# Cross-attention with a routed feed-forward layer: K projected three batches ahead, and the cutting of the expert weights freed from the shift chain

### What does this kernel compute?

```python
def attention(x1, x2):                       # x1 [8,100,256] normalised, x2 [8,361,256]
    Q = split_heads(x1 @ Wq + bq); K = split_heads(x2 @ Wk + bk); V = split_heads(x2 @ Wv + bv)
    attn = softmax(einsum("bhqd,bhkd->bhqk", Q, K) / sqrt(16))
    return merge(einsum("bhqk,bhkd->bhqd", attn, V)) @ Wo + bo

x = x + attention(layernorm(x), ctx)
h = layernorm(x).reshape(800, 256)
scores = softmax(h @ router_w)
sel = top_k(scores + expert_bias, 2)         # gates are the unbiased scores
x = x + swiglu(h, sw1, sw2, sw3) + sum_k(score_k * swiglu(h, w1[sel_k], w2[sel_k], w3[sel_k]))
```

### What was edited?

K of a batch is projected one iteration earlier (three batches ahead), K of batch 2 ahead of the loop; a third DRAM buffer holds its pieces. SP issues the first half of a stack load ahead of the next store, and context loads one batch earlier. V of the last batch moves from iteration 6 to iteration 5, and iteration 5 projects no K. `cut_weights` waits for its weights alone.

```diff
-        k_dram = [... for i in range(2)]
+        k_dram = [... for i in range(3)]
...
-                sp.dma_start(k_dram[b.odd][m]...
+                sp.dma_start(k_dram[b.n % 3][m]...
...
             sp.dma_start(eb_row[:, :], expert_bias.partition_broadcast(SQ)).then_inc(d_late, 16)
+            load_ctx(at(2))
             sp.wait_ge(s_kones, 6)
             store_k(at(0), 0)
             store_q(0, 0)
@@
             stack_k(at(0), 0)
             stack_q_parts(0)
             stack_k(at(0), 1)
-            load_ctx(at(2))
             store_k(at(1), 0)
             store_k(at(1), 1)
             stack_k(at(1), 0)
             stack_k(at(1), 1)
+            store_k(at(2), 0)
+            store_k(at(2), 1)
             for m in range(KC):
                 store_q(1, m)
+            load_ctx(at(3))
 
             def iteration(i, weights):
                 if i.n == 0:
                     stack_q_parts(1)
-                store_k(i.plus(2), 0)
+                if i.n + 4 < B:
+                    load_ctx(i.plus(4))
+                stack_k(i.plus(2), 0)
                 if i.n + 3 < B:
-                    load_ctx(i.plus(3))
-                store_k(i.plus(2), 1)
+                    for m in range(KC):
+                        store_k(i.plus(3), m)
                 load_weights(weights)
-                stack_k(i.plus(2), 0)
                 stack_k(i.plus(2), 1)
@@ POOL
             def cut_weights(e, shifts=0):
                 gp.wait_ge(d_w[e], 48)
                 for n, (upper, lower, raw) in enumerate(weight_parts(e)):
                     wait_count(gp, s_mp, shifts + n if shifts else 0)
...
-            split_k(at(3))
-            cut_weights(E, KC * 2 + 1)
-            split_k(at(4))
-            cut_weights(0, KC * 3 + 1)
-            split_k(at(5))
-            rstd_of(3, LN2[0])
-            cut_weights(1, KC * 4 + 1)
-            split_k(at(6))
-            cut_weights(2, KC * 5 + 1)
-            split_k(at(7))
-            rstd_of(4, LN2[1])
-            cut_weights(3, KC * 6 + 1)
-            cut_weights(4, KC * 7 + 1)
+            for n in range(5):
+                split_k(at(n))
+            cut_weights(E)
+            split_k(at(5))
+            cut_weights(0)
+            split_k(at(6))
+            rstd_of(3, LN2[0])
+            cut_weights(1)
+            split_k(at(7))
+            cut_weights(2)
+            rstd_of(4, LN2[1])
+            cut_weights(3)
+            cut_weights(4)
@@ ScalarE
             query(1)
+            ctx_hi(at(2))
+            for m in range(KC):
+                evacuate_k(at(2), m)
...
                 if project:
-                    ctx_hi(i.plus(2))
+                    ctx_hi(i.plus(3))
...
                         for m in range(KC):
-                            evacuate_k(i.plus(2), m)
+                            evacuate_k(i.plus(3), m)
@@ TensorE
             def project_k(b, m):
                 if m == 0:
                     pe.wait_ge(s_ct_lo, KC * (b.n + 1))
-                wait_count(pe, s_v_ev, 2 * b.n - 1 + m)
+                wait_count(pe, s_v_ev, 1 + m if b.n == 1 else 2 * b.n - 3 + m)
+                if b.n == 2:
+                    pe.wait_ge(s_k_ev, KC + m + 1)
@@ project_v
                     if t == 0:
-                        pe.wait_ge(s_k_ev, KC * (b.n + 1))
+                        pe.wait_ge(s_k_ev, KC * min(b.n + 2, B) if b.n else KC)
@@
             query(1)
+            ctx_transposes(at(2))
+            for m in range(KC):
+                project_k(at(2), m)
             project_v(at(1), [0])
@@ iteration
                 if project:
-                    ctx_transposes(i.plus(2))
+                    ctx_transposes(i.plus(3))
...
                         if project:
-                            project_k(i.plus(2), 0)
+                            project_k(i.plus(3), 0)
...
-            iteration(at(B - 3), ahead=0)
-            iteration(at(B - 2), project=False, ahead=1)
+            iteration(at(B - 3), project=False)
+            iteration(at(B - 2), project=False, ahead=0)
             iteration(at(B - 1), project=False, maxima=False, ahead=0)
@@ VectorE
             cut_query(1)
+            ctx_lo(at(2))
             maxima_and_shifts(at(0), banks=first_max_banks)
 
             def iteration(i, project=True, maxima=True, before=True):
                 if project:
-                    ctx_lo(i.plus(2))
+                    ctx_lo(i.plus(3))
...
-            iteration(at(B - 3))
+            iteration(at(B - 3), project=False)
```

More of the change, by code:

```diff
@@ L259, in xattn_ffn @@
         y_dram = nc.dram_tensor("expert_rows", [NT * TOPK, D], F32, kind="Internal").ap()
-        k_dram = [nc.dram_tensor(f"k_parts{i}", [KC, HM, HD, PARTS, SK], BF16, kind="Internal").ap() for i in range(2)]
+        k_dram = [nc.dram_tensor(f"k_parts{i}", [KC, HM, HD, PARTS, SK], BF16, kind="Internal").ap() for i in range(3)]
         bank = [ctx.enter_context(nc.psum_tensor(f"bank{i}", [P, BANK], F32)) for i in range(8)]
@@ L451, in store_k @@
                 sp.wait_ge(s_kp, KC * b.n + m + 1)
-                sp.dma_start(k_dram[b.odd][m].rearrange("h d k t -> (h d) k t"), kp[:, m, :, :]).then_inc(d_k[m], 16)
+                sp.dma_start(k_dram[b.n % 3][m].rearrange("h d k t -> (h d) k t"), kp[:, m, :, :]).then_inc(d_k[m], 16)
             def stack_k(b, m):
@@ L463, in stack_k @@
                     sp.dma_start(kst[b.odd][first:first + parts * HD, m * HM:(m + 1) * HM, 0:SK],
-                                 k_dram[b.odd][m][:, :, 0:parts, :].rearrange("h d k t -> (d k) h t")
+                                 k_dram[b.n % 3][m][:, :, 0:parts, :].rearrange("h d k t -> (d k) h t")
                                  ).then_inc(d_kst[b.odd][m], 16)
@@ L638, in cut_weights @@
                 ins.then_inc(s_w, 1)
-            split_k(at(0))
-            split_k(at(1))
-            split_k(at(2))
-            split_k(at(3))
-            cut_weights(E, KC * 2 + 1)
-            split_k(at(4))
-            cut_weights(0, KC * 3 + 1)
+            for n in range(5):
+                split_k(at(n))
+            cut_weights(E)
             split_k(at(5))
+            cut_weights(0)
+            split_k(at(6))
             rstd_of(3, LN2[0])
-            cut_weights(1, KC * 4 + 1)
-            split_k(at(6))
-            cut_weights(2, KC * 5 + 1)
+            cut_weights(1)
             split_k(at(7))
+            cut_weights(2)
             rstd_of(4, LN2[1])
-            cut_weights(3, KC * 6 + 1)
-            cut_weights(4, KC * 7 + 1)
+            cut_weights(3)
+            cut_weights(4)
             rstd_of(5, LN2[2])
@@ L815, in _ @@
             query(1)
+            ctx_hi(at(2))
+            for m in range(KC):
+                evacuate_k(at(2), m)
             def iteration(i, project=True, maxima=True, before=True):
                 if project:
-                    ctx_hi(i.plus(2))
-                if not project and maxima:
+                    ctx_hi(i.plus(3))
+                if i.n == B - 2:
                     xn2_hi(0)
@@ L823, in iteration @@
                     evacuate_sums(i.plus(-1))
-                if project:
+                if maxima:
                     evacuate_v(i.plus(1))
-                if not maxima:
-                    evacuate_v(i)
                 for g in range(G):
@@ L831, in iteration @@
                         for m in range(KC):
-                            evacuate_k(i.plus(2), m)
[L833 to L837, removed]
+                            evacuate_k(i.plus(3), m)
+                    if g == 0 and i.n == B - 2:
+                        logits_transposed(0)
+                    if g == 0 and not maxima:
+                        xn2_hi(1)
                     if g == 1 and before:
@@ L848, in _ @@
             act.activation(rw_part[0][:, :, :], rw_sb[:, :, :], ACT.Copy).then_inc(s_rw_hi, 1)
-            for n in range(1, B - 2):
+            for n in range(1, B - 3):
                 iteration(at(n))
+            iteration(at(B - 3), project=False)
             iteration(at(B - 2), project=False)
@@ L884, in ctx_transposes @@
                 pe.wait_ge(d_cx[b.odd], 32 * (b.pair + 1))
-                wait_count(pe, s_m_rd, H * (b.n - 1))
+                wait_count(pe, s_m_rd, H * (b.n - 2))
                 for c in range(KC):
@@ L1085, in maximum @@
                         if maxima and max_banks[h] not in max_banks[:h] and max_banks[h] == 7:
-                            pe.wait_ge(s_k_ev, KC * (i.n + 3) if project else KC * B)
+                            if project:
+                                pe.wait_ge(s_k_ev, KC * (i.n + 4))
+                            else:
+                                pe.wait_ge(s_v_ev, 2 * (i.n + 2))
                         if maxima:
@@ L1096, in iteration @@
                         if project:
-                            pe.wait_ge(s_ct_lo, KC * (i.n + 3))
-                        if not project and maxima:
+                            pe.wait_ge(s_ct_lo, KC * (i.n + 4))
```

(20 more changed lines are left out.)

### What did one profiled run look like?

How to read it: one execution, slowest core, us unless ns; L and a number is a source line. 1 busy time by engine, 2 the same in 40 slices (tenths; PEclk the granted TensorE clock), 3 DMA queues, 4 the chain that set the end, 5 groups by cost and what they waited for, 6 DMA issues and landing times.

```text
span 324.7 us, 6423 instructions
## 1 busy us (share of the span) xinstructions
PE 239.8 (74%) x2262; PEld 190.4 (59%) x2262; DVE 196.1 (60%) x548; ACT 142.9 (44%) x326; POOL 135.5 (42%) x147
## 2 busy tenths in 40 slices
PE   0297458955798979969796896866617999999960
PEld 0186235744777768767674675643515888888740
DVE  4857356641365855747757477287872556655576
ACT  1255202834265765456644455343503455545310
POOL 8972300400163653626537217302027377774200
PEclk9999957997599997989979699798755999999995
DMA  6607999799469492974917922130003232340053
GB/s 148 188 34 186 166 200 138 156 200 243 60 185 192 118 220 53 240 117 128 222 25 208 182 89 97 27 110 1 13 1 97 51 97 83 84 102 19 18 184 104
DMA packets 41063, 38.86 MB, mean 120 GB/s; under 512 B 4363, under 2 KB 37143, under 8 KB 41032
## 3 DMA queue, kind: packets, MB, share of 16 engines
q1 hardware_dynamic: 39112, 34.19, 48.7%
q0 software_dynamic: 1920, 4.27, 4.7%
HBM read 29.50 MB, written 9.92 MB: 121 GB/s over the span
## 4 chain that ended last, share of the span: by engine, by line
PE 43%; DVE 20%; DMA 19%; SPq 7%; issue 5%; POOL 3%; ACT 2%; POOLq 0%; ACTq 0%; DVEq 0%
PE bank L1216 12%; DMA kst<-k_parts 7%; DMA k_parts<-kp 5%; PE bank L898 5%; PE bank L1239 4%; DMA q_parts<-qp 3%; PE bank L927 3%; DVE negm L1347 3%; SPq L478 3%; DMA x_all<-in_x_dram 3%; PE bank L952 3%; SPq L463 3%; PE bank L944 2%; PE bank L975 2%; PE bank L1243 2%
## 5 line engine op out<-in xcount | busy, mean ns | idle before, releaser
L1347 DVE TENSOR_REDUCE negm<-bank 100x1 f32<-100x361 f32 x128 | 63.0, 528 | 55.0 <-PE bank L927 54.8
L738 ACT ACTIVATE probs<-bank 128x400 f32<-128x400 f32 x96 | 45.6, 510 | 19.4 <-PE bank L944 18.1
L927 PE MATMUL bank<-kst,qst 115*100 115x361 bf16 x128 | 38.3, 352 | 20.6 <-DMA kst<-k_parts 7.6
L619 POOL TENSOR_TENSOR kr<-kf,kp 128x361 f32<-128x361 f32 x16 | 14.0, 873 | 79.4 <-ACT kp L714 79.4
L944 PE MATMUL bank<-qst,kst 115*128 115x100 bf16 x384 | 32.7, 215 | 3.0 <-ACT qst L730 2.7
L1216 PE MATMUL bank<-w_experts,xTb 128*128 x120 | 33.4, 417 | 0.4 <-issue 0.4
L663 POOL DMA_INDIRECT xg<-xn_rows,row_in x20 | 21.5, 1077 | 22.7 <-DVE row_in L1566 16.9
L927 PEld LDWEIGHTS bank<-kst,qst 115*100 115x100 bf16 x128 | 15.6, 137 | 26.0 <-issue 18.1
L944 PEld LDWEIGHTS bank<-qst,kst 115*128 115x128 bf16 x384 | 23.7, 101 | 11.8 <-ACT qst L730 4.3
L898 PE MATMUL bank<-ct_part,wkv_part 128*128 128x362 f32 x96 | 26.7, 440 | 4.6 <-DVE wkv_part L1397 3.8
L1573 DVE TENSOR_TENSOR hid<-bank,sil 128x256 f32<-128x256 f32 (+1 forms) x28 | 11.9, 425 | 25.6 <-ACT sil L778 25.4
(11 more groups left out here) (180 smaller groups left out, 474.0 us busy)
## 6 DMA issues: line engine op xcount, KB each, us to landing
kst<-k_parts SPq DMA_DIRECT2D x32, 270.8 KB, 6.9
w_experts_raw<-in_L_ffn_w_dram SPq DMA_DIRECT2D x24, 256.0 KB, 3.8
k_parts<-kp SPq DMA_DIRECT2D x16, 270.8 KB, 3.2
qst<-q_parts SPq DMA_DIRECT2D x14, 200.0 KB, 7.0
cx<-in_ctx_dram SPq DMA_DIRECT2D x8, 256.0 KB, 4.7
yb<-expert_rows SPq DMA_DIRECT2D x8, 200.0 KB
kst<-k_parts SPq DMA_DIRECT2D x16, 90.2 KB, 7.9
q_parts<-qp SPq DMA_DIRECT2D x4, 300.0 KB, 5.4
```

The source lines that it names most:

```text
L619: gp.tensor_tensor(kr[:, m, :], kf[:, m, :], kp[:, m, 0, :], ALU.subtract).then_inc(s_gp, 1)
L738: act.activation(probs[g % 2][:, c, :], s_bank[c][:, 0:GQ], ACT.Exp, scale=SCALE).then_inc(s_exp, 1)
L927: pe.matmul(bank[banks[h]][0:SQ, 0:SK], queries(b, 0, ROWS, h), kst[b.odd][0:ROWS, h, 0:SK], start=True, stop=True).then_inc(s_m_mm, 1)
L1347: ve.tensor_reduce(negm[:, h:h + 1, 0], bank[banks[h]][0:SQ, 0:SK], AX_X, ALU.max, negate=True).then_inc(s_m_rd, 1)
```

### How long did it take before?

| | |
|---|---|
| time of the profiled execution, its span | 326.48 us, 324.7 us |
| mean granted TensorE clock | 0.883 of full |
| busy: TensorE, VectorE, ScalarE, POOL | 239.8, 196.1, 142.9, 135.5 us |
| TensorE busy in 20-us stretches from 80 to 200 us | 16.37, 17.50, 17.00, 17.27, 13.52, 18.17 us |
| share of the 16 DMA engines from 20, 40 and 60 us on, 20 us each | 0.78, 1.05, 0.98 |
| first maxima of iterations 1 to 4 (start) | 83.08, 103.33, 122.03, 142.37 us |
| router and rows (200 to 246 us), experts' blocks (246 us on) | not touched by the change |

### What was expected?

From 83 us on, the prediction took a lap (K projected, cut, stored, stacked) and TensorE itself to bound the kernel in turn. Its terms, +1.5 - 3.1 - 4 = -5.6 us, gave about 325 us, range 319.5 to 331.

### Faster or slower?

The kernel now needs 1.9% more time.

The changed kernel took 335.84 us (median of 4 runs, 334.37 to 336.85) against 331.03 us beside it: 1.019 times as long, 95% interval 1.013 to 1.024. The span of its profiled execution is 334.6 us against 324.7 us, the mean granted clock of TensorE 0.864 against 0.883.

The account below looks back on a forecast made before the run.

Parts of the forecast that it names:

- The freed pieces: Weight pieces on POOL running beside the shift chain: named only within the slower case, as slowing the chain, without a figure.
- the prediction's slower side: Maxima 11 us late, rows' wait eating the 4 us, and weight pieces slowing the shift chain: about 334 us; slower 0.16.
- a later start: Ahead of the loop, in the slower case: the first maxima begin 11 us late instead of 7.
- a wait for rows: Batch 6 waits for VectorE's rows, within 7.0 us of waits; in the slower case this eats the 4 us gain.
- the loop's start: Maxima 7 us later and a context wait use up the 8.2 us gained around iteration 0: net 1.5 us lost.
- Three later laps: Laps after the first: TensorE's waits for the stack of K go, gaining 3.1 us.
- the stack's waits: TensorE waits 6.7 us for K's stack: 3.63 us in iteration 1, 3.1 us in two later iterations; all expected to go.
- Iterations 5 and 6: Iteration 5 projects no K (5.2 us), iteration 6 no V (three times 0.90 us); counted as 4 us gained.
- The store of K: Ahead of the loop: batch 1's store, perhaps 2 us sooner than 49.28 us, holds batch 2's K; maxima at about 50.5 us.

### Why was the prediction wrong?

The forecast was 325 us, faster; the kernel took 335.8 us, slower. The main cause of the loss is the second part of the change: weight pieces on POOL, no longer kept behind the shift chain (the four short operations by which VectorE cuts the row maxima in three), run beside short operations of VectorE and hold them, up to 2.3 us each, until an instruction of POOL ends. With the waits for the shift chains put back, and K still one batch further ahead, the kernel took 314.6 us, 21 us less than the changed kernel and 16 us less than the kernel before. With only these waits taken from the kernel before, it took 338.2 us against 330.9 us.

The spans of the profiled executions, from each iteration's first shift transpose on TensorE to the next (a lap), in us. The profiled execution of the kernel before was among its fastest, so the spans put K further ahead at 12.2 us where the medians put it at 16.3:

| | before | changed | K ahead, waits back | changed, smaller pieces |
|---|---|---|---|---|
| start to iteration 0's | 66.91 | 77.71 | 76.89 | 78.27 |
| from there to iteration 4's (four laps) | 87.28 | 80.84 | 67.89 | 69.14 |
| to iteration 5's | 20.75 | 24.58 | 19.37 | 18.94 |
| to iteration 6's | 19.06 | 22.77 | 19.20 | 18.17 |
| to the end | 130.7 | 128.7 | 129.2 | 128.1 |
| span | 324.7 | 334.6 | 312.5 | 312.6 |

- **The freed pieces were given no price.** The prediction named them only within its way to the slower side, without a figure, and its sum left them out. This is the step that failed: they are worth 334.6 - 312.5 = 22.1 us of span, 13.0 us in the four laps, 5.2 and 3.6 us in iterations 5 and 6. The changed kernel's trace shows an operation of eight elements a partition that took 2.06 us and ended with POOL's subtraction, where it had taken 0.16 us. With POOL's instructions cut to 256 columns the longest such hold fell to 0.58 us and the kernel took 314.0 us, so what counts is the length of POOL's single instruction, not the amount of its work (POOL was busy 143.2 us there, 134.3 us in the changed kernel). That the prediction's slower side, 334 us, came close to the measured time is luck: 4 us of it were a later start and 4 us a wait for rows, which leaves about 1 us for the pieces.
- **The kernel before already showed a hold.** One row of VectorE and one of POOL from it:

```profile
159.19 1.07 DVE L1321 TENSOR_SCALAR var_eps<-mv 100x2 f32<-100x2 f32 x1
```

```profile
158.96 1.27 POOL L637 TENSOR_TENSOR w_experts<-w_experts_raw,w_experts 128x512 fp32r<-128x512 f32 x1
```

  An operation of two elements a partition lasted 1.07 us, until POOL's piece ended (160.23 us). In that kernel POOL also stood waiting for the shift chains, 25.1 us with the experts' weights and 3.8 us with the shared expert's, so the pieces would move as soon as these waits went.
- **The Trainium skill has the rule.** Its page "SBUF — State Buffer", section "Who interferes with whom", says that VectorE and GpSimd share one pair of SBUF ports as an exclusive lock for a whole instruction, that a VectorE operation with two SBUF inputs contends with a GpSimd instruction that reads SBUF, and that the later one blocks. By that rule the chain's last operation, with two SBUF inputs, waits for POOL's subtraction while a reduction from PSUM does not; the trace agrees (2.06 us, and 0.52 us unchanged). Operations with one input were held too (the 1.07 us above, and a cast of 1.69 us in the changed kernel); a rule for two inputs doesn't cover them, and no run here separates what holds them.
- **A hold can cost more than its length.** In the changed kernel TensorE's granted clock is down after each hold in a lap: 0.57 over the 3.8 us that follow an idle time of 2.59 us, and 0.50, its lower level of 1.2 GHz, from 172 to 176 us, behind the wait of 5.44 us. TensorE is busy 17.3 us in such a lap, 15.8 us in a lap at full granted clock. With the waits back all four laps show a granted clock of 1.00 and take 16.8 to 17.4 us. It doesn't always fall: with the wait put back for one expert's weights alone (327.3 us), two of four such waits, of 2.59 and 2.58 us, were followed by a granted clock of 1.00 and two, of 2.60 and 3.26 us, by 0.50. What decides is open.
- **K further ahead was mis-sized, in the right direction.** The sum gave it 5.6 us; in the spans it is 324.7 - 312.5 = 12.2 us. That is a second error, of size. Of its terms: the loop's start was forecast to lose 1.5 us net; iteration 0's shift transpose came 10.0 us later, but the first lap fell from 28.92 to 16.91 us, a net gain of 2.0 us. Three later laps were to gain 3.1 us, the sum of the stack's waits in two of them; they gained 7.4 us (17.75, 20.30 and 20.31 us became 16.82, 17.35 and 16.81 us). The prediction left out a wait of 1.98 us in the middle of one of them, which the profile put down to no engine and not to the stack. It also left out the clock: over the 3.8 us behind this wait and behind the stack's of 2.02 us the granted clock was 0.57 and 0.59, and TensorE was busy 17.3 us in each of these two laps where it is busy 15.8 us now. Iterations 5 and 6 were to gain 4 us and gained 1.2 us. What lies behind iteration 6's first shift transpose gained the last 1.5 us.
- **The store of K did hold the start, as forecast.** TensorE waited 7.26 us for K of batch 2 to leave its bank, and the maxima began at 52.70 us; 50.5 us was forecast, 43.56 us was before. The store of K of batch 1 landed at 49.93 us in the changed kernel (49.28 us before), not the 2 us sooner that were assumed.

### What carries over to other kernels?

When a change lifts an ordering wait from a GpSimd job, read from the trace which short VectorE operations will then run beside it, and give each one on the critical path the length of GpSimd's longest single instruction as a price; several operations of one chain can each pay it. If the job needn't be ordered for its data, keep the wait or cut its instructions short: sub-pieces of 256 columns did here as well as the wait, with no order to maintain. And before busy time is taken as a floor for a lap, look at the granted clock of the same stretch.

### What was not expected of the hardware?

A VectorE operation that takes 0.16 us alone lasted up to 2.33 us beside a weight piece, float32 and int32 alike (a bitwise AND of 100 by 16 integers took 2.33 us). In the changed kernel idle times of 2.6 to 3.3 us on TensorE also cost about 1.3 us each after they had ended: with the waits back the four laps are 13.0 us shorter, of which 9.0 us are the shorter waits (2.59, 2.60, 3.26 and 2.58 less four times 0.50 us), and the remaining 4 us lie in the three laps that follow a hold, at a granted clock of 0.92 against 1.00. Idle times of the same length need not do this: in the run with the wait put back for one expert's weights, the lap behind a wait of 2.59 us had a granted clock of 0.99 and took 19.58 us, its two neighbours, behind 2.60 and 3.26 us, had 0.85 and took 21.61 and 21.51 us.
